# Two of the decoder's three row turnings on two row tiles, with new orders on every engine

**Trace summary.** One profiled execution on the slowest core, in us unless ns is written; L12 is line 12 of the kernel. 1 busy time (PEld: TensorE's weight loads), 2 busy tenths in 40 slices (PEclk: granted clock), 3 DMA queues, 4 the chain that ended last, 5 costly groups with the idle time before them and its releaser, 6 DMA issues.

```text
span 2161.3 us, 94660 instructions
## 1 busy us (share of the span) xinstructions
PE 2105.5 (97%) x31012; PEld 1794.4 (83%) x31012; DVE 1746.3 (81%) x8710; ACT 1772.9 (82%) x7347; POOL 1431.8 (66%) x2631
## 2 busy tenths in 40 slices
PE   7789999999999999999999999999999999999997
PEld 5667888888888888888888888888888888888875
DVE  3558888888888888888888888888888888888865
ACT  2268888888888888888888888888888888888863
POOL 1246776776766767777677677776676777767743
PEclk9999999999999999999999999999999999999999
DMA  7534444544444555444554444454444454444432
GB/s 175 127 99 100 109 97 104 135 119 122 103 101 107 128 124 126 98 101 103 130 128 119 105 105 99 119 133 123 107 97 105 119 133 118 108 101 107 97 80 59
DMA packets 279547, 241.33 MB, mean 112 GB/s; under 512 B 45020, under 2 KB 271428, under 8 KB 279492
## 3 DMA queue, kind: packets, MB, share of 16 engines
q1 hardware_dynamic: 279412, 240.18, 46.5%
q10 hardware_dynamic: 80, 0.49, 0.1%
HBM read 31.89 MB, written 1.05 MB: 15 GB/s over the span
## 4 chain that ended last, share of the span: by engine, by line
PE 90%; POOL 1%; issue 1%; ACT 1%; DVE 1%; POOLq 0%; DVEq 0%; ACTq 0%
PE bank L1167 57%; PE bank L1223 17%; PE bank L1259 8%; PE bank L1249 7%; POOL L_probs L1737 1%; ACT L_c_probs L1545 0%; ACT L_probs L1545 0%; PE bank L1292 0%; PE bank L1320 0%; PE bank L1288 0%; PE bank L1310 0%; DVE L_masked L1867 0%; POOL L_c_probs L1737 0%; DVE L_c_masked L1867 0%; PE bank L1348 0%
## 5 line engine op out<-in xcount | busy, mean ns | idle before, releaser
L1545 ACT ACTIVATE L_probs<-L_masked,L_least 128x128 f32<-128x128 f32 x1536 | 593.0, 392 | 6.0 <-DVE L_least L1867 6.0
L1545 ACT ACTIVATE L_c_probs<-L_c_masked,L_c_least 128x120 f32<-128x120 f32 x1536 | 582.5, 388 | 0.0
L1737 POOL TENSOR_TENSOR L_c_probs<-L_c_probs,L_c_part 128x480 f32<-128x480 f32 x384 | 376.8, 992 | 234.0 <-DVE L_c_part L1886 234.0
L1737 POOL TENSOR_TENSOR L_probs<-L_probs,L_part 128x512 f32<-128x512 f32 x384 | 391.3, 1040 | 97.7 <-DVE L_part L1886 97.7
L1867 DVE CUSTOM_DVE_ANT_0 L_masked<-bank,L_sa_mask_now 128x128 f32<-128x128 f32 x1536 | 342.1, 284 | 14.6 <-issue 13.4
L1867 DVE CUSTOM_DVE_ANT_0 L_c_masked<-bank,L_ca_mask_now 128x120 f32<-128x120 f32 x1536 | 329.2, 275 | 8.7 <-ACT L_c_probs L1545 4.0
L1545 ACT ACTIVATION_READ_ACCUMULATOR L_c_probs<-L_c_masked,L_c_least 128x1 f32 x1536 | 296.0, 193 | 0.0
L1545 ACT ACTIVATION_READ_ACCUMULATOR L_probs<-L_masked,L_least 128x1 f32 x1536 | 294.4, 192 | 0.0
L1945 DVE STREAM_TRANSPOSE L_blocks<-L_probs 128x1024 f32<-128x1024 f32 x192 | 238.6, 1243 | 9.2 <-POOL L_probs L1737 7.6
L1945 DVE STREAM_TRANSPOSE L_c_blocks<-L_c_probs 128x1024 f32<-128x1024 f32 x192 | 233.8, 1218 | 0.9 <-POOL L_c_probs L1737 0.9
L1223 PE MATMUL bank<-L_kT,L_qT 64*128 64x128 f32 x3072 | 223.1, 285 | 3.0 <-DVE L_least L1867 3.0
(11 more groups left out here) (187 smaller groups left out, 4304.6 us busy)
## 6 DMA issues: line engine op xcount, KB each, us to landing
L_pT<-L_blocks SPq DMA_DIRECT2D x768, 128.0 KB, 2.6
L_c_pT<-L_c_blocks SPq DMA_DIRECT2D x768, 128.0 KB, 2.6
comb_q<-in_caqT SPq DMA_DIRECT2D x6, 512.0 KB, 4.0
comb_o<-in_L_xattn_ca_ow SPq DMA_DIRECT2D x6, 512.0 KB, 5.7
L_cq<-L_cq_all SPq DMA_DIRECT2D x12, 256.0 KB, 2.8
L_sa_wo<-in_L_xattn_sa_ow SPq DMA_DIRECT2D x6, 512.0 KB, 3.9
L_co<-L_co_all SPq DMA_DIRECT2D x6, 512.0 KB, 3.3
L_w<-in_L_xattn_ff_w SPq DMA_DIRECT2D x12, 256.0 KB, 2.9
```

The costliest lines, as they stand in the source:

```text
L1545: last = nc.scalar.activation(probs[g // 2][:, g % 2 * GH + j, :, 0:w], masked[g % 2][:, j, :].rearrange("q (b c) -> q b c", b=BLK), ACT.E ...
L1737: nc.gpsimd.tensor_tensor(these, these, over, ALU.mult).then_inc(ready[g], 1)
```

**Timings so far.**

| | before |
|---|---|
| median of 3 runs | 2168.94 us |
| the profiled execution: time, span | 2163.31 us, 2161.3 us |
| TensorE matmuls busy | 2105.5 us (97%) |
| TensorE weight loads busy | 1794.4 us (83%) |
| VectorE busy | 1746.3 us (81%) |
| ScalarE busy | 1772.9 us (82%) |
| GpSimd busy | 1431.8 us (66%) |
| one body in the middle of the decoder (1000.18 to 1020.76 us) | 20.58 us |
| granted TensorE clock, mean | 0.995 |
| chain of waits: TensorE's share | 90% |

**Reference program.**

```python
def step(t, p):                                   # B, ST, SS = 16, 128, 120; TD 128, SD 64
    tn = _ln(t, norm_g, norm_b)                   # H 16 heads of D 64, FF 512, L 6 layers
    t = _mha(tn, tn, skv, sq, sow, sob, tgt_mask) + t
    tn = _ln(t, norm_g, norm_b)
    t = _mha(src, tn, ckv, cq, cow, cob, src_mask) + t
    tn = _ln(t, pg, pb)
    t = t + (jax.nn.relu(tn @ w1 + b1) @ w2 + b2)
    return (t, None)
out, _ = jax.lax.scan(step, tgt, stacked)
```

**Modification.**

- Cross-attention's turning (`ca_turn`) and the feed-forward's (`ff_turn`) run on two row tiles: each contracts 64 of the rows with a 64x64 corner of the identity and writes 64 columns, the first half to the bank of self-attention's values, the second to that of cross-attention's. The two banks are one tensor now, `values`, so that ScalarE reads both with one instruction. Such a turning waits until both banks are free. Self-attention's turning stays as it was, and so do all in the last bodies.
- In TensorE's order `ca_turn` now stands right before self-attention's first scores, and `ff_turn` right behind cross-attention's second scores, where a column piece stood between them before.
- The orders of all five engines are changed, and some copies out of PSUM change engines; both are listed below the diff.

```diff
-        banks = [ctx.enter_context(nc.psum_tensor(f"bank{i}", [128, 512], F32)) for i in range(8)]
+        banks = [bank(i) for i in range(4)]
+        values = ctx.enter_context(nc.psum_tensor("values", [128, 2, 512], F32))
+        banks += [values[:, 0, :], values[:, 1, :]] + [bank(i) for i in (6, 7)]
...
-        pv_users = (("sa_outputs0", oT_ready[0], 1),
+        pv_users = (("ca_turn", ca.tnT_ready, 0),
+                    ("ff_turn", ff.tnT_ready, -3),
+                    ("sa_outputs0", oT_ready[0], 1),
                     ("sa_outputs1", oT_ready[1], 1))
...
+        def two_banks(st, n):
+            return st is not sa and not (isinstance(n, int) and n >= N - 1)
...
-                    def turn(st, k, bank, users, name):
+                    def turn(st, k, name):
                         need(st.z_done, k)
-                        free(users, name)
-                        last = halves(bank[:, 0:S], st.z[:, :], ident[:, :])
+                        free(cpv_users, name)
+                        if two_banks(st, n):
+                            free(pv_users, name)
+                            for e in range(2):
+                                rows = slice(e * D, (e + 1) * D)
+                                last = nc.tensor.matmul(values[:, e, 0:D], st.z[rows, :], ident[rows, rows], start=True, stop=True)
+                        else:
+                            last = halves(cpv_b[:, 0:S], st.z[:, :], ident[:, :])
                         last.then_inc(st.turned, 1)
...
-                        nc.scalar.activation(st.tnT[:, :], bank[:, 0:st.turns * S], ACT.Identity, bias=offset[:, 0:1],
+                        rows = values[:, :, 0:D] if two_banks(st, n) else cpv_b[:, 0:S].rearrange("p (e q) -> p e q", e=2)
+                        nc.scalar.activation(st.tnT[:, :].rearrange("p (e q) -> p e q", e=2), rows, ACT.Identity, bias=offset[:, 0:1],
                                              scale=gain[:, 0:1]).then_inc(st.tnT_ready, 1)
```

More of the change, by code:

```diff
@@ L98, in build @@
         l3_weights = ContextWeights(sb, "L3")
-        decoder(nc, a, sb, sem, banks, t_all, ctxT, ctx_all, ident, started, ahead, l3_weights, mhalf, sa, tail)
+        decoder(nc, a, sb, sem, banks, t_all, ctxT, ctx_all, ident, started, ahead, l3_weights, mhalf, sa, tail, values)
 class Ahead:
@@ L776, in _, with decoder @@
                                                     ALU.mult).then_inc(masks_ready, 1)
-def decoder(nc, a, sb_, sem_, banks, t_all, ctxT, ctx_all, ident, started, ahead, l3_weights, mhalf, sa, tail):
+def decoder(nc, a, sb_, sem_, banks, t_all, ctxT, ctx_all, ident, started, ahead, l3_weights, mhalf, sa, tail, values):
     with ExitStack() as ctx:
@@ L1097, in body @@
                         sa_move(0, 1)
[L1098 to L1101, removed]
                     arrived(w_up, -4)
                     arrived(w_b1, -4)
+                    arrived(w_b2, -4)
                     arrived(w_down, -4)
+                    next_layer(load_k, w_k[0], 2, 0)
                     next_layer(load_q, w_q[0], 2, 0)
-                    next_layer(load_k, w_k[1], 2, 1)
-                    next_layer(load_k, w_k[0], 2, 0)
+                    next_layer(load_q, w_q[1], 2, 1)
                     next_layer(load_sob, w_sob, 1)
+                    next_layer(load_cq, w_cq[1], -1, 1)
+                    next_layer(load_cob, w_cob, -2)
                     next_layer(load_co, w_co, -3)
-                    if live(n, -2):
-                        ca_move(1, -2)
+                    if live(n, 1):
+                        sa_move(1, 1)
                     arrived(w_v[0], 1)
@@ L1114, in body @@
                     arrived(w_so, 0)
-                    next_layer(load_q, w_q[1], 2, 1)
+                    next_layer(load_k, w_k[1], 2, 1)
+                    next_layer(load_cq, w_cq[0], 0, 0)
+                    next_layer(load_pre, w_pre, -3)
+                    if live(n, -2):
+                        ca_move(1, -2)
+                    arrived(w_k[0], 2)
+                    arrived(w_q[0], 2)
+                    arrived(w_q[1], 2)
+                    arrived(w_sob, 1)
+                    arrived(w_cq[1], -1)
+                    arrived(w_cob, -2)
+                    arrived(w_co, -3)
+                    next_layer(load_up, w_up, -3)
+                    next_layer(load_b1, w_b1, -3)
                     next_layer(load_b2, w_b2, -3)
-                    if live(n, 1):
-                        sa_move(1, 1)
-                    arrived(w_q[0], 2)
+                    next_layer(load_down, w_down, -3)
+                    if live(n, -1):
+                        ca_move(0, -1)
                     arrived(w_k[1], 2)
-                    arrived(w_k[0], 2)
-                    arrived(w_sob, 1)
-                    arrived(w_co, -3)
+                    arrived(w_cq[0], 0)
+                    arrived(w_pre, -3)
                 def ints(lo, hi):
@@ L1149, in body @@
                     need, held = counted(pe, at)
-                    moved = moves(pe, n, (-2, 1))
+                    moved = moves(pe, n, (-3, -2, 1))
                     def free(users, name):
@@ L1365, in feed_down @@
                         last.then_inc(down_done, 1)
+                    if live(n, -3):
+                        ca_outputs(1, -3)
                     if live(n, 0):
@@ L1390, in body @@
                     if live(n, 2):
+                        key(0, 2)
+                    if live(n, -1):
+                        ca_query(1, -1)
+                    if live(n, 2):
                         query(0, 2)
-                    if live(n, -2):
-                        ca_outputs(0, -2)
                     if live(n, 2):
-                        key(1, 2)
-                    if live(n, 2):
-                        key(0, 2)
+                        query(1, 2)
                     if live(n, 0):
                         ca_turn(0)
-                    if live(n, 2):
-                        query(1, 2)
                     if live(n, 2):
@@ L1422, in body @@
                     if live(n, 0):
-                        ca_query(1, 0)
+                        ca_query(0, 0)
+                    if live(n, 2):
+                        key(1, 2)
                     if live(n, 1):
                         sa_outputs(0, 1)
+                    if live(n, -2):
+                        ca_outputs(0, -2)
                     if live(n, -3):
@@ L1449, in body @@
                     if live(n, 2):
+                        value(0, 2)
+                    if live(n, 2):
                         value(1, 2)
-                    if live(n, -2):
-                        ca_outputs(1, -2)
                     if is_body(n, -2):
@@ L1464, in body @@
                         l3_project(3, c0)
+                        l3_probs(4, s0)
                         l3_turn(5, s1, (l3.t_ready, 2))
-                        l3_probs(4, s0)
+                        l3_values(4, s0)
                         l3_query(5, c1, (l3.q_ready, 5))
-                        l3_values(4, s0)
+                        l3_project(4, s0)
                         l3_scores(5, s1)
-                        l3_project(4, s0)
                         l3_probs(5, pv_b, (l3.t_ready, 3))
@@ L1520, in body, with affine @@
                         need, lambda out, in_, scale=1.0: nc.scalar.activation(out, in_, ACT.Copy, scale=scale))
-                    def affine(st, k, bank, gain, offset):
+                    def affine(st, k, gain, offset):
                         need(st.turned, k)
-                        nc.scalar.activation(st.tnT[:, :], bank[:, 0:st.turns * S], ACT.Identity, bias=offset[:, 0:1],
+                        rows = values[:, :, 0:D] if two_banks(st, n) else cpv_b[:, 0:S].rearrange("p (e q) -> p e q", e=2)
+                        nc.scalar.activation(st.tnT[:, :].rearrange("p (e q) -> p e q", e=2), rows, ACT.Identity, bias=offset[:, 0:1],
                                              scale=gain[:, 0:1]).then_inc(st.tnT_ready, 1)
@@ L1606, in body @@
                     if live(n, 2):
-                        query_copy(0, 2)
-                    if live(n, -2):
-                        ca_output_copy(0, -2)
+                        key_copy(0, 2)
+                    if live(n, -1):
+                        ca_query_copy(1, -1)
+                    if live(n, -1):
+                        ca_exps(0, -1)
                     if live(n, 2):
-                        key_copy(1, 2)
-                    if live(n, 2):
-                        key_copy(0, 2)
+                        query_copy(1, 2)
                     if live(n, 0):
                         ca_affine(0)
-                    if live(n, -1):
-                        ca_exps(0, -1)
                     if live(n, -1):
@@ L1643, in body @@
                         ca_query_copy(0, 0)
+                    if live(n, -1):
+                        ca_exps(2, -1)
+                    if live(n, 2):
```

(43 more changed lines are left out.)

57 lines of the change are left out of this document (18 added, 39 removed).

**Predicted.** The prediction took TensorE to bound the decoder: from 2169 us it subtracted 12 us (0.13 us x 96 items for the turnings), with no term for waits, giving 2157 us, range 2143 to 2176 us with 8 chances in 10.

**Outcome.** Run time went up by 1.8%.

The changed kernel takes 2203.74 us (median of 4 runs, 2199.94 to 2205.21) beside 2168.09 us for the kernel before (4 runs). The ratio is 1.0176, with a 95% interval of 1.0158 to 1.0194: slower by 36 us.

What follows compares the result with a forecast made beforehand.

Steps and rivals of the forecast that it cites:

- TensorE bounds the decoder: In a steady stretch TensorE is busy all of 300 us, VectorE 255, ScalarE 263; time TensorE loses is won without waits.
- no new wait of weight: In a decoder body, one more ScalarE copy doesn't fill its free time, so no significant wait was expected.
- The moved copies give ScalarE one more: In each body ScalarE gains one copy and VectorE loses one; ScalarE has 2.5 us free of 20.6 us.
- The gain of the turnings: Two turnings in 96 items: at best 21 us; after loads 0.02 and 0.11 us each item, 12 us in all.
- a pair on row tiles takes about 0.245 us nearly whatever streams: Scores' row form: four pairs take 0.99 us with 128 columns, 0.98 us with 120, so about 0.245 us a pair.
- The entry into the row form stays: Two stretches of row tiles a body before and after; query's 0.98 us against 0.88 us for four column pairs.
- The strongest way to the other side: Turnings grow 0.025 us each (5 us), bank waits add 0.05 us a body (5 us): 2179 us; slower outcome 0.15.

**Why the prediction was wrong.**

The main cause of the outcome, 36 us slower: the new order of TensorE's pieces. It puts four projections in a row behind cross-attention's output projection, all into two PSUM banks in turn, and what empties one of these banks doesn't fit under them. The four projections took 3.93 us in a body (one turn of the decoder's loop, 20.58 us before) where the kernel before took 3.60 us for the same work, 0.33 us in each of 96 items. Two waits make up most of it. The cross query waits 0.16 us for VectorE's add behind the output projection. The second query waits for ScalarE's copy of the cross query: from the start of one to the start of the other 1.87 us pass, while two projections fill 1.75 us. With the turnings put back to their old form and bank and the new orders kept, the kernel took 2205.12 us, so the orders alone account for the slowdown. With half of the columns left out of the add and of the copies behind the first key and the cross query it took 2191.98 us, with as much left out of other reads of these banks 2201.99 us. So 10 of the 36 us are shown by shortening these reads; the rest of the body's share is read from the trace of the changed kernel.

**TensorE bounds the decoder, so what it loses is won, as long as the orders bring no waits.** The first half was right. The condition was the step that failed: no new wait of weight was expected, the sum had no term for one, and 0.33 us a body came (0.16, 0.03 and 0.15 us). TensorE's busy share of 300 us in 300 us hid this in both profiles, as records of matmuls overlap; 0.875 us for a projection against its start-to-start time shows it.

**The moved copies give ScalarE one more, and it has 2.5 us free in a body.** True and beside the point. The argument counted load; what mattered was the time from a bank's last write to its refill, and ScalarE stood idle for 0.47 us ahead of the copy that ended the second wait, VectorE for 1.14 us ahead of the add that ended the first. The lists of TensorE's orders point to it: four neighbours on two banks, where the list before has a values product and a turning between them. They don't give its size. With the kernel before changed only so that the values product moved behind the last projection, the kernel took 2200.34 us, but 0.24 us a body of it was a wait in another bank, and the waits between the projections were 0.11 us, as the same add started 0.29 us behind the output projection and not 0.41 us; why it starts later in the new orders is open.

**The gain of the turnings: 21 us at best, 12 us after the loads.** There was a gain, and it was a third of the size. Both turnings with the scores and the cross query beside them went from 3.34 to 3.30 us, 0.04 us a body or 4 us, where 0.13 us were expected. A turning by itself takes 0.27 us in row form against 0.22 us before, and it takes the place of an entry or a leaving of the row form that then is missing from the scores (0.99 to 0.95 us, 0.98 to 0.89 us). The first turning kept about nothing and the second 0.05 us, not 0.02 and 0.11 us. One reading under this estimate was wrong: that a pair on row tiles takes about 0.245 us nearly whatever streams, from 0.99 us for scores of 128 columns and 0.98 us for 120. The 0.98 us held the leaving of row tiles as well, and the 0.99 us 0.04 us of the entry. Between other row pieces the two took 0.95 and 0.89 us, which is 128 to 120, so there the time went with the columns; what holds a turning of 64 columns at 0.27 us was not tried. The Trainium skill says in "TensorE: Matmul & The Clock Gate", at "LDWEIGHTS (loading the stationary operand)", that a weight load's time goes by the columns of the stationary operand and not by the rows it contracts, at 1/1.2 ns each. The trace agrees in the difference: 64 columns more lengthened the load record from 137 to 187 ns, 50 ns where the page's figure gives an estimate of 53 ns. A turning in row form halves the columns that stream and doubles those of each load.

**The entry into the row form stays.** Right: the piece ahead of row tiles takes 0.11 us more before and after. The Trainium skill says in "TensorEngine Tiling (Array Packing)", at Key Properties, that a change of the tiling mode drains TensorE. The trace agrees that a change costs time: a query is 0.98 us ahead of row tiles and 0.87 us ahead of column tiles, and a set of scores on 120 columns 0.98 us ahead of column tiles and 0.89 us ahead of another row piece.

**The strongest way to the other side: each turning grows, and both values' banks with the new orders add 0.05 us of waits a body, 2179 us.** The outcome went this way, but not by these steps. The turnings with their neighbours gained 0.04 us a body and didn't grow. The waits were underrated by a factor of nearly seven, and put to the wrong banks: with the new orders and both banks held the time is about the same as with one bank (2203.74 and 2205.12 us). Where the orders are the old ones and only the two turnings change form and place, holding both banks does cost: 2214.61 us, with 0.35 us of wait in a body for ScalarE's late read of the feed-forward's turning. The new orders cure this wait and pay nearly as much among the projections.

**What the sum left out.** The ends of the program: from the last turning of self-attention to the end the profiled execution took 124.3 us after and 114.1 us before. The new orders with the old turnings show 122.3 us, the old orders with the new turnings 117.3 us, so most of it goes with the orders, which move the second cross query and a values product a body later. Part is the clock: one stretch of 8.87 us there was granted 0.50, and the 66 us behind it 0.91, where the like stretches before show 0.81 and 0.95. How the 10 us divide is open.

What stays open besides: the rest of the decoder's middle (32.2 us measured over 95 items, 28.5 us from the bodies), and whether an order exists that keeps both the turnings and the spacing; with one values product moved back between key and cross query the kernel took 2199.48 us, 36 us over the kernel before beside which it ran, as a wait of 0.13 us for a key copy opened ahead of the second scores and the end grew to 127.7 us.

**What to carry to other kernels.**

Pieces that share few PSUM banks need a spacing: take the round trip of a bank (start of a fill to the earliest refill, 1.87 us here for a projection and ScalarE's copy) from the trace, and compare it with what stands between two users in the new order, before comparing any engine's load. Check with the records which read a refill waited for: a copy that ends 0.24 us ahead of the refill is not the one. Short pieces from other banks are the filler; taking a 0.22 us turning from between two projections cost 0.13 us, and its row form with its new neighbours gained 0.04 us for two turnings. In a pipeline this tight a removed wait can be followed by the next (0.13 us and 0.09 us here), so check the whole body from start to start.

**What the runs showed of the hardware.**

- Two row tiles with half the columns to stream are no faster than two column tiles in float32: 0.27 us for a turning of 64 columns on 64x128 stationary tiles, 0.22 us for 128 columns on 128x64, each with what follows it.
- Inside a stretch of row tiles the same four pairs take 0.95 us with 128 columns and 0.89 us with 120.
- Leaving row tiles costs about as much as entering them: 0.98 against 0.89 us for the same scores, 0.98 against 0.87 us for the same query.
- The granted clock fell at the end of the program, where TensorE has gaps. In the kernel after it sat idle for 0.61, 1.56, 1.00 and 1.24 us, among others, before it was granted 0.50 for 8.87 us. These windows of the kernel after show it (stretch, length, busy us of PE, PEld, DVE, ACT, POOL, then the clock, the DMA share and GB/s), with a cross query in the second of them:

```profile
2079.00:2128.13 49.13, 43.63 (x616) 35.62 (x613) 35.39 (x176) 34.25 (x146) 29.07 (x57) 0.99 0.40 93
2128.13:2137.00 8.87, 8.87 (x44) 5.87 (x46) 1.21 (x6) 3.84 (x16) 2.34 (x3) 0.50 0.10 26
...
2132.12 1.97 PE L1178 MATMUL bank<-L_ca_tnT,L_cq 128*64 128x128 f32 x16
```

The granted 0.50 is the lower of the two levels, 1.2 GHz; sixteen records of a cross query then took 1.97 us where they take 1.09 us at 2.4 GHz.
